# A gated cross-attention block on one core: GpSimd splits the transposed attention output, spare contraction rows mask 32 keys, and the order of the stages changes

## What was changed

- GpSimd makes both parts of the transposed attention output. ScalarE copies it from PSUM to a new float32 tile `o_f` (semaphore `ot_cp`), and a new `split_out` on GpSimd, first in both its sections, writes `o_t`'s high part and then its low part. VectorE's `out_t` is gone. `project_qk` now waits for ScalarE's copy instead of VectorE's low part, since only the PSUM bank has to be free.
- The spare contraction rows (row 3 of each 4) hold a mask of 32 keys: in `k_stk` row 4k+3 is 1 at key k, in `q_stk` it is -2^100 for the queries before k. They are written in the setup by four `affine_select`s. The mask matmuls then cover keys 32 to 127 of each head alone, 384 columns instead of 512.
- `IN_T` lies in bank 5, the bank of the up projection, instead of bank 4. `inputs_t` waits for VectorE's reading of up (`gu_ok[1]`) in place of `xqt_ok`, and the wait for ScalarE's copy stands before the up matmuls and not before the gate matmuls.
- The order of the parts changes on TensorE, ScalarE, VectorE and GpSimd.

```diff
-MASKED = -1e30
+MASKED = -2.0 ** 100
+    FREE = 3
@@ setup, GpSimd
-                    nc.gpsimd.memset(k_stk[n][:, :, :, :, :, :].bitcast(F32), 0.0)
-                    nc.gpsimd.memset(q_stk[n][:, :, :, :, :].bitcast(F32), 0.0)
+                    nc.gpsimd.memset(k_stk[n][:, :, :, :, :, :].bitcast(F32), 0.0).then_inc(vz, 1)
+                    nc.gpsimd.memset(q_stk[n][:, :, :, :, :].bitcast(F32), 0.0).then_inc(vz, 1)
...
+                for n in range(2):
+                    k_rows = k_stk[n][:, :, :, :, :, :].rearrange("p a h c s k -> p (a h c s) k")
+                    q_rows = q_stk[n][:, :, :, :, :].rearrange("p h c s q -> p (h c s) q")
+                    nc.gpsimd.affine_select(out=k_rows, in_=k_rows.bitcast(F32), compare_op=ALU.not_equal, fill=1.0, base=FREE,
+                                            pattern=[[0, 4 * HB * DC], [STEP, P]], channel_multiplier=-1).then_inc(vz, 1)
+                    nc.gpsimd.affine_select(out=q_rows, in_=q_rows.bitcast(F32), compare_op=ALU.is_ge, fill=MASKED, base=FREE,
+                                            pattern=[[0, 2 * HB * DC], [STEP, P]], channel_multiplier=-1).then_inc(vz, 1)
+                pool.wait_ge(vz, 10)
...
-        IN_T, B6, B7 = bank(4), bank(6), bank(7)
+        IN_T, B6, B7 = bank(5), bank(6), bank(7)
@@ TensorE, scores
-                        nc.tensor.matmul(S_B[half][:, b * BANK:(b + 1) * BANK], ident_b[:, :],
-                                         causal[:, :].unsqueeze(1).to_broadcast((P, 4, P)),
+                        late = S_B[half][:, b * BANK:(b + 1) * BANK].rearrange("p (h k) -> p h k", k=P)[:, :, PAIR_HD:P]
+                        nc.tensor.matmul(late, ident_b[:, :],
+                                         causal[:, PAIR_HD:P].unsqueeze(1).to_broadcast((P, 4, P - PAIR_HD)),
                                          start=True, stop=False, skip_group_check=True)
@@ TensorE, inputs_t, project_qk, gate_up
-                    if c.ffn:
-                        pe.wait_ge(xqt_ok, c.tile(2))
+                    wait(pe, gu_ok[1], c.tile(3))
...
-                        pe.wait_ge(ot_lo, c.tile(1))
+                        pe.wait_ge(ot_cp, c.tile(1))
...
-                        if c.projects:
-                            pe.wait_ge(ctx_cp if c.s == 0 else xn_cp, c.pair(0))
...
+                        if half == 0 and dst is UP and c.projects:
+                            pe.wait_ge(ctx_cp if c.s == 0 else xn_cp, c.pair(0))
@@ ScalarE, out_t
-                    nc.scalar.copy(o_t[:, HI].rearrange("p c q -> p (c q)"), OT_PS).then_inc(ot_hi, 1)
+                    wait(act, ot_lo, c.tile(2))
+                    nc.scalar.copy(o_f[:, :], OT_PS).then_inc(ot_cp, 1)
@@ VectorE
-                def out_t(c):
-                    dve.wait_ge(ot_hi, c.tile(1))
-                    nc.vector.tensor_tensor(o_t[:, LO].rearrange("p c q -> p (c q)"), OT_PS,
-                                            o_t[:, HI].rearrange("p c q -> p (c q)").bitcast(F32), ALU.subtract).then_inc(ot_lo, 1)
@@ GpSimd
+                def split_out(c):
+                    pool.wait_ge(ot_cp, c.tile(1))
+                    wait(pool, xo_mm, c.tile(2))
+                    hi, lo = (o_t[:, n].rearrange("p c q -> p (c q)") for n in (HI, LO))
+                    nc.gpsimd.tensor_scalar(hi, o_f[:, :], 1.0, 0.0, ALU.mult, ALU.add).then_inc(ot_hi, 1)
+                    pool.wait_ge(ot_hi, c.tile(1))
+                    nc.gpsimd.tensor_tensor(lo, o_f[:, :], hi.bitcast(F32), ALU.subtract).then_inc(ot_lo, 1)
```

More of the change, by code:

```diff
@@ L306, in flamingo_block @@
         o_n = sb("o_n", [P, D])
+        o_f = sb("o_f", [P, D])
         xc = sb("xc", [P, D])
@@ L606, in body @@
                     if c.s == 0:
+                        if c.projects:
+                            inputs_t(c)
                         if c.ffn:
                             quant_t(c)
+                        if c.outp:
+                            out_natural(c)
                         if c.attn:
                             scores(c.t, 1)
[L611 to L614, removed]
                         if c.down:
@@ L648, in body @@
                             gate_up(c, 0)
+                        if c.attn:
+                            scores(c.t, 1)
                         if c.down:
@@ L660, in body @@
                             out_proj(c)
+                        if c.attn:
+                            shifted_t(c, 1)
                         if c.projects:
                             project_qk(c)
+                            project_v(c)
                         if c.attn:
-                            shifted_t(c, 1)
+                            values(c, 1)
+                            values(c, 0)
                         if c.ahead:
                             scores(c.t + 1, 0)
[L667 to L671, removed]
                 walk(pe, body)
@@ L767, in body @@
                             exp(c, 0)
+                        if c.ffn:
+                            tanh(c, 1)
                         if c.outp:
                             centre(c)
-                        if c.ffn:
-                            tanh(c, 1)
+                        if c.attn:
+                            exp(c, 1)
                         if c.projects:
@@ L791, in body @@
                             shift(c)
+                            exp(c, 0)
                         if c.ffn:
                             tanh(c, 1)
[L794 to L797, removed]
                         if c.outp:
@@ L802, in body @@
                         if c.projects:
-                            project_v(c)
+                            project_qk(c)
                         if c.attn:
                             values(c)
+                        if c.projects:
+                            project_v(c)
                 walk(act, body)
@@ L921, in body @@
                             top(c, 0)
-                            shift(c)
                         if c.outp:
                             out_natural(c)
+                        if c.attn:
+                            top(c, 1)
                         if c.norm:
@@ L927, in body @@
                         if c.attn:
-                            top(c, 1)
-                        if c.outp:
-                            out_t(c)
+                            shift(c)
                         if c.down:
@@ L938, in body @@
                             first_norm(c)
+                        if c.ffn:
+                            gated(c, 1)
                         if c.outp:
@@ L946, in body @@
                             top(c, 0)
-                            shift(c)
                         if c.outp:
                             out_natural(c)
+                        if c.norm:
+                            norm_stats(c)
                         if c.attn:
+                            shift(c)
                             top(c, 1)
-                        if c.norm:
-                            first_norm(c)
                         if c.ffn:
                             gated(c, 0)
-                        if c.outp:
-                            out_t(c)
                         if c.down:
```

26 lines of the change are left out of this document (13 added, 13 removed).

## The computation

```python
def attention(querys, keys, values):           # 16 heads of 16
    q, k, v = heads(querys @ Wq.T + bq), heads(keys @ Wk.T + bk), heads(values @ Wv.T + bv)
    scores = where(causal, q @ k.T / 4, -inf)
    return merge(softmax(scores) @ v) @ Wo.T + bo

def bitlinear(x, w):                            # ternary weights, activations rounded to 8 bits by row
    return act_quant(x) @ weight_quant(w).T

def ffn(x):                                     # 256 -> 1024 -> 256
    return bitlinear(silu(bitlinear(x, w_gate)) * bitlinear(x, w_up), w_down)

x = x + tanh(g_xattn) * attention(layernorm(x), ctx, ctx)
x = x + tanh(g_ffn) * ffn(layernorm(x))
```

## Baseline

| | |
|---|---|
| median of three runs | 1727.05 us |
| the profiled execution | 1726.53 us |
| its span in the trace | 1724.8 us |
| mean granted TensorE clock | 0.989 of full |
| TensorE busy | 1604.0 us, 93% |
| VectorE busy | 1442.1 us, 84% |
| ScalarE busy | 1352.3 us, 78% |
| GpSimd busy | 1142.5 us, 66% |
| DMA | 158.31 MB, 92 GB/s on average |

### Profiler output for the unedited kernel

The page is one execution under the profiler, slowest core; times in us unless marked ns, Lnnn a source line. Parts: engine busy times, 40 slices in busy tenths (PEclk is TensorE's granted clock), DMA queues, the critical chain, the costliest instruction groups (busy, mean ns, idle before and its releaser), DMA issues. The chain is left out here.

```text
span 1724.8 us, 45975 instructions
## 1 busy us (share of the span) xinstructions
PE 1604.0 (93%) x15430; PEld 1305.7 (76%) x15430; DVE 1442.1 (84%) x3097; ACT 1352.3 (78%) x3145; POOL 1142.5 (66%) x1873
## 2 busy tenths in 40 slices
PE   3699999999999999999999999999999999999985
PEld 2577777777778778777777877877777787787763
DVE  5288888888888888888888888888888888888884
ACT  2388888888788888888878888888888888888873
POOL 3567667676776766767677677676666767766632
PEclk9899999999999999999999999999999999999997
DMA  3322232223223223222322322322332232232210
GB/s 119 108 96 84 93 102 97 87 95 111 82 85 111 84 90 106 89 95 94 108 88 84 111 84 87 108 85 95 99 102 89 88 111 84 84 111 84 86 41 13
DMA packets 116600, 158.31 MB, mean 92 GB/s; under 512 B 14608, under 2 KB 66960, under 8 KB 116368
## 3 DMA queue, kind: packets, MB, share of 16 engines
q1 hardware_dynamic: 115088, 155.24, 27.3%
q10 hardware_dynamic: 1280, 0.14, 0.1%
HBM read 37.88 MB, written 16.78 MB: 32 GB/s over the span
## 5 line engine op out<-in xcount | busy, mean ns | idle before, releaser
L818 DVE TENSOR_REDUCE row_max<-psum 128x8 f32<-128x1024 f32 x256 | 311.6, 1217 | 19.4 <-PE psum L477 19.0
L690 ACT ACTIVATE s_low<-psum,row_max 128x128 f32<-128x128 f32 x1024 | 279.1, 400 | 0.3 <-DVE row_max L818 0.3
L697 ACT ACTIVATE prob_t<-psum 128x1024 f32<-128x1024 f32 x256 | 271.6, 1061 | 2.1
L487 PE MATMUL psum<-ident,s_low 128*128 128x128 f32 x2048 | 265.3, 272 | 0.7 <-ACT s_low L682 0.7
L995 POOL TENSOR_TENSOR ln<-ln,minus_half 128x1 f32<-128x1 f32 x128 | 70.2, 549 | 256.4 <-DVE ln L867 256.4
L487 PEld LDWEIGHTS psum<-ident,s_low 128*128 128x128 f32 x2048 | 230.7, 141 | 2.4 <-issue 1.1
L477 PE MATMUL psum<-k_stk,q_stk 128*128 128x256 f32 x1024 | 210.9, 328 | 0.0
L705 ACT ACTIVATE th<-psum,sm 128x512 f32<-128x512 f32 x256 | 179.7, 702 | 18.7 <-PE psum L578 17.8
L578 PE MATMUL psum<-wg_t,xq_t 128*128 128x512 f16 x512 | 154.0, 382 | 42.1 <-ACT x_f L715 22.8
L477 PEld LDWEIGHTS psum<-k_stk,q_stk 128*128 128x128 f32 x1024 | 158.4, 190 | 37.0 <-DMA k_stk<-k_t 0.3
L846 DVE TENSOR_TENSOR h<-gu,psum 128x512 f32<-128x512 f32 x256 | 175.8, 687 | 8.9
(11 more groups left out here) (112 smaller groups left out, 3682.8 us busy)
## 6 DMA issues: line engine op xcount, KB each, us to landing
k_stk<-k_t SPq DMA_DIRECT2D x384, 128.0 KB, 2.3
q_stk<-q_t SPq DMA_DIRECT2D x192, 256.0 KB, 2.5
c_in<-in_ctx SPq DMA_DIRECT2D x64, 256.0 KB
x_in<-in_x SPq DMA_DIRECT2D x64, 256.0 KB
out<-y SPq DMA_DIRECT2D x128, 128.0 KB
g_nat<-in_L_ffn_w_gate SPq DMA_DIRECT2D x1, 1024.0 KB, 8.6
g_nat<-in_L_ffn_w_up SPq DMA_DIRECT2D x1, 1024.0 KB, 11.0
g_nat<-in_L_ffn_w_down SPq DMA_DIRECT2D x1, 1024.0 KB, 12.9
```

Source lines behind the costliest of these rows:

```text
L487: last = nc.tensor.transpose(S_B[half][:, n * P:(n + 1) * P], s_low[:, HPC * half + n, :], ident[:, :])
L690: last = nc.scalar.activation(s_low[:, HPC + n, :], S_B[1][:, n * P:(n + 1) * P], ACT.Identity, bias=row_max[:, HPC + n:HPC + n + 1])
L697: nc.scalar.activation(prob_t[:, HPC * half:HPC * (half + 1), :].rearrange("p h k -> p (h k)"), S_B[half], ACT.Exp).then_inc(p_ok[half], 1)
L818: nc.vector.tensor_reduce(out=row_max[:, HPC * half:HPC * (half + 1)], in_=S_B[half].rearrange("p (h k) -> p h k", k=P), axis=AX.X, op=ALU ...
```

## Measured

Run time went down by 1.5%.

The changed kernel takes 1701.02 us (median of 4, 1698.91 to 1703.74) against 1727.05: ratio 0.9854, 95% interval 0.9837 to 0.9871. The forecast was 1710 and faster; the profiled execution fell from 1726.53 to 1700.89, 25.6 us.

The account below looks back on a forecast made before the run. TensorE was taken as the longest engine, held 1.6 us a pair above its own work by a cycle through ScalarE's and VectorE's answers. 1726.53 - 18.3 (61 pairs) + 2 (end) = 1710.2, said as 1710; range 1678 to 1744.

Parts of the forecast that it names:

- Mask: Mask matmuls of 384 instead of 512 columns: 0.107 us less for each score group, 0.43 a pair.
- rival 2: The score weights' load sets the pace, so the mask saves nothing: 25.3 us a pair, 1722 us; chance 0.17.
- Order: New order of parts laid out by hand for both sections: a pair of 25.10 us against 25.40, 18.3 over 61 pairs.
- out_natural: In section s=1 on TensorE, behind quant_t: a new wait of 0.29 us for ScalarE's o_raw.
- projection: Query projection on TensorE in s=1: a wait of 0.1 us for GpSimd's split inputs, no slack left.
- h: VectorE's result that the second gate_up in s=0 waits for: a wait of 0.4 us, start at V+7.45.
- V: Start of the scores of half 0 that open a pair, the zero point of section s=0.
- W: End of the values of s=0, where section s=1 opens: V+12.75 us; the pair ends 12.35 later.
- Split: GpSimd makes both parts of o: 1.4 us from o_f to both; VectorE loses 0.41 in each section.
- Rival 1: GpSimd becomes the bound in s=1, the projection waiting for its inputs: slower, priced at 1744 us; chance 0.23.
- Setup: Four affine_selects on GpSimd before the loop: taken as 0; a rounding instruction could wait 2 to 5 us once.
- End: Last sections, with little overlap: the split's 1.4 us stands bare against 0.4, so 2 us added (0 to 3).

Follow-up runs that it names:

- the fastest version: Changed kernel with GpSimd's split in s=0 only, the setup's bias copy on ScalarE and VectorE clearing odd pairs' stacks: 1686.81 us, ratio 0.9776.

## Review

### Why the prediction was right

1. *Mask.* 0.107 a group is right (a group 0.81 against 0.91). That the load of weights sets the pace is out. Its share on the path was mis-sized: my rival 2 counted two of four groups, the runs show 0.27 and 0.30, some three.
2. *Order.* Each wait stands where it was put: values 0.17 (0.2), out_natural 0.2 (0.29), projection 0.21 (0.1), h at V+7.33 (7.45), W at V+12.62 (12.75), the next pair at W+12.35 (12.35). The 0.13 too much in s=0 comes from ScalarE's first shift, 1.26 behind top and not 1.33, and from hand-overs. With 60 to 61 pairs this is 8 of the 9.3 us between the forecast of 1710.2 and the profiled execution. What the sum did not do is part order from mask: by its words the waits grow from 1.6 to 1.7 and the mask pays for everything. The runs give order and bank 0.24 of their own.
3. *Split.* 1.4 us from o_f to both parts was taken; o_f ends at 811.07, the parts at 812.38: 1.3. Rival 1 named the right place: the projection waits for GpSimd. The wait is 0.21, twice the 0.1 of the sum, because the transposes ahead of it need 0.79 and not 0.87; it is under the 0.3 from which that rival decides. But the runs put a sign on it that the prediction didn't: the split in s=1 is a loss, and in s=0 all but nothing, in a kernel where VectorE waits anyway. The gain is mask and order, 0.30 and 0.24, less 0.10 to 0.13. So the forecast of "faster" holds in spite of the part that heads the change.
4. *Setup.* The term taken as 0 was wrong: the loop starts 3.0 later. The rows gave the length of the four nearly (11.7 us measured, 14.9 taken), but no row showed the two engines at once, and I took the absence for a price of nothing. The price that the prediction worked out beside it, 2 to 5 us once, is what happened: 3.4, and it was the copy of 0.28 and not the rounding that met the affine_select. The Trainium skill (SBUF — State Buffer, "SBUF: two separate sides") says of a GpSimd instruction and a VectorE instruction in a two-port mode that whichever starts first keeps the other out for its whole length. The trace agrees for this copy: it ends 0.15 after the affine_select. What reached the first value products was 1.5, because the fill was 1.6 shorter; that is luck, not part of the prediction.
5. *End.* I added 2 for the bare split; the end gained 0.6. That term is refuted; its cause is open. Two other executions with the same loop ended in 81.4 and not 82.8, so the 0.6 itself is no more than what executions differ by.

Sum: 26.5 for 18.3, less 1.5 for 0, plus 0.6 for -2. The last two terms miss by 1.5 and 2.6 in opposite directions and nearly cancel, by chance.

### What to carry to other kernels

Lay the new order out by hand from measured distances between starts, bank by bank: which group covers each round trip through another engine. Here that gave the two sections within 0.13 us of the measured 12.62 and 12.35. Judge an operation moved to a less busy engine by what is queued behind it there, not by busy shares: GpSimd was at 66%, VectorE at 84%, and the move still cost 0.13 us a pair. And before adding long GpSimd instructions to a setup, see whether VectorE copies or rescales between SBUF tiles at that time.

### What was not expected of the hardware

A VectorE copy of 256 float32 columns between SBUF tiles took 3.46 to 3.86 us in five kernels when an affine_select of 3.83 us was under way, and 0.28 otherwise. It was issued 0.1 to 0.5 us into the affine_select and ended at 24.21 to 24.23 in all five, so the earlier it was issued, the longer it took. Beside a later affine_select a 2048-column rescaling took 2.21 against 1.29. VectorE's reductions from SBUF (2.28 for 2048 columns) and its reads of PSUM kept their lengths beside the same GpSimd instructions. In the fastest version VectorE's memset of 4096 columns (3.47) ran beside GpSimd's (3.51, as long as in the kernel before). No run shows VectorE's memset alone, but neither waited for the other's end:

```profile
1.71 3.47 DVE L276 MEMSET k_stk<- 128x4096 f32 x1 [1.71 <-PEq L1124]
2.52 3.51 POOL L205 MEMSET k_stk<- 128x4096 f32 x1
```
